# Work moved across three borders of a four-phase transformer kernel: inputs normalised in the phase before, last stores among the next phase's loads, keys and queries one head later

## The edit

The latents and context of the first turn of the projections are loaded, measured and normalised in the MLP's last turn, into the places of its buffers `H` and `HS`; the first two pieces of the weights go into its `staging`, and the constants are loaded there too. The wait for the store of the MLP's last rows is moved into the projections, which now have a place in `R` for each of the other four pieces. The last turn's stores of queries and keys are issued in the cross attention: queries at its start, the two sides of the keys behind the first head's loads. GpSimd's split of the output weights moves from the start of that phase behind its second head. In the attention, keys 4 and 5 and queries 4 and 5 stand one head later. Cut to its core:

```diff
@@ -152,7 +152,8 @@
 
 
     plan = {1: [("y", 0)], 2: [("y", 1)], 3: [("k", 2)], 4: [("q", 2)], 5: [("y", 2)], 6: [("y", 3)], 7: [("k", 3)], 8: [("q", 3)],
-            9: [("x", 0), ("x", 1)], 10: [("x", 2), ("x", 3)], 11: [("k", 4)], 12: [("q", 4)], 13: [("k", 5)], 14: [("q", 5)]}
+            9: [("x", 0), ("x", 1)], 10: [("x", 2), ("x", 3)], 12: [("k", 4)], 13: [("q", 4)], 14: [("k", 5)], 15: [("q", 5)]}
+
     def schedule(behind, ahead):
 
         order = []
...
@@ -823,6 +824,11 @@
 
         bank = [ctx.enter_context(nc.psum_tensor(f"m_bank{k}", [P, 512], F32)) for k in range(8)]
 
+        SLOTS = 4
+        H = sb("H", [P, TT, E])
+        HS = sb("HS", [P, TT, E])
+        staging = sb("staging", [P, SLOTS // 2, SW])
+        R = sb("R", [P, TT, E])
         w1_h = sb("w1_h", [P, FT, FF], F32R)
         w1_l = sb("w1_l", [P, FT, FF], F32R)
         w2_h = sb("w2_h", [P, GT, E], F32R)
...
@@ -927,6 +927,13 @@
                     sp.wait_ge(hs_ready, i * TT + TT)
                     sp.wait_ge(rh_ready, i * TT + TT)
                     sp.dma_start(H[:, :, :], rows(h_d, i + 1)).then_inc(h_loaded, 16)
+                else:
+                    n = f"x{FT - 1}"
+                    sp.wait_ge(full[bank_of(n)], count(n, B - 2))
+                    ahead["load_context"](sp)
+                    sp.wait_ge(rh_ready, i * TT + TT)
+                    ahead["load_latents"](sp)
+                    ahead["load_first_weights"](sp)
                 sp.wait_ge(x1_ready, i * TT + TT)
                 sp.dma_start(rows(x1_d, i), R[:, :, :]).then_inc(x1_stored, 16)
 
...
-            sp.wait_ge(x1_stored, 16 * B + 1)
             sp.wait_ge(mask_stored, 16)
...
+                    if g == 9 and ends:
+                        ahead["norm"]["power"](pool, 0)
...
+                    if ends:
+                        for k in {7: range(0, TT), 8: range(TT, 2 * TT)}.get(g, ()):
+                            ahead["measure"](dve, k, 0)
+                        if g == 9:
+                            ahead["norm"]["aggregate"](dve, 0)
+                        for k in {11: range(0, TT), 12: range(TT, 2 * TT)}.get(g, ()):
+                            ahead["scale"](dve, k, 0)
...
+def projection_inputs(nc, sem, keep, a, x1_d, ctx_d, w_loaded):
...
+        XL = sb("XL", [P, TT, E])
+        XC = sb("XC", [P, TT, E])
+        first = sb("first_weights", [P, 2, 2 * H2 * D2])
...
+    def load_latents(sp):
+        sp.dma_start(XL[:, :, :], rows(x1_d, 0)).then_inc(x_loaded, 16)
+
+    def load_context(sp):
+        sp.dma_start(XC[:, :, :], rows(ctx_d, 0)).then_inc(ctx_loaded, 16)
+
+    def load_first_weights(sp):
+        for k in range(2):
+            sp.dma_start(first[:, k, :], a['L0_xattn_W_kv'][k * P:(k + 1) * P, :]).then_inc(w_loaded[k], 16)
+        for dst, src in consts:
+            sp.dma_start(dst, src, allow_slow_non_contiguous=True).then_inc(loaded, 16)
...
+    def measure(dve, k, i):
+        if k == 0:
+            dve.wait_ge(x_loaded, i * 16 + 16)
+        elif k == TT:
+            dve.wait_ge(ctx_loaded, i * 16 + 16)
+        X, t = tiles[k]
+        norm["measure"](dve, X[:, t, :], k, i)
+
+    def scale(dve, k, i):
+        X, t = tiles[k]
+        norm["apply"](dve, X[:, t, :], X[:, t, :], k, i).then_inc(xn_ready, 1)
...
+        EARLY = 2
+        LATER = 4
+        stage = R[:, 0:LATER * SW // W, :].rearrange("p n w -> p (n w)").rearrange("p (s n) -> p s n", s=LATER)
...
-            flat = stage[:, s % SLOTS, :]
+            flat = first_weights[:, s, :] if s < EARLY else stage[:, s - EARLY, :]
...
+        def last_queries(sp):
+
+            n = f"rT{FT - 1}"
+            sp.wait_ge(free[bank_end(n)], count_end(n, 0) + 1)
+            store_queries(sp, B - 1)
+
+        def last_keys(sp, side):
+
+            n = f"rT{(side + 2) * FT - 1}"
+            sp.wait_ge(free[bank_end(n)], count_end(n, 0) + 1)
+            store_keys(sp, B - 1, side)
...
-            for dst, src in consts:
-                sp.dma_start(dst, src, allow_slow_non_contiguous=True).then_inc(loaded, 16)
-            sp.dma_start(XL[:, :, :], rows(x1_d, 0)).then_inc(x_loaded, 16)
-            sp.dma_start(XC[:, :, :], rows(ctx_d, 0)).then_inc(ctx_loaded, 16)
             for s, (src, hi, _) in enumerate(pieces):
-                if s >= SLOTS:
-                    sp.wait_ge(w_split, s - SLOTS + 1)
-                sp.dma_start(staged(s, hi), src).then_inc(w_loaded[s % SLOTS], 16)
+                if s >= EARLY:
+                    sp.dma_start(staged(s, hi), src).then_inc(w_loaded[s], 16)
+            sp.wait_ge(x1_stored, 16 * B + 1)
...
-            n = f"rT{FT - 1}"
-            sp.wait_ge(free[bank_end(n)], count_end(n, 0) + 1)
-            store_queries(B - 1)
-            for side in range(2):
-                n = f"rT{(side + 2) * FT - 1}"
-                sp.wait_ge(free[bank_end(n)], count_end(n, 0) + 1)
-                store_keys(B - 1, side)
             sp.wait_ge(ctx_loaded, 16 * B)
...
-                act.wait_ge(w_loaded[s % SLOTS], 16 * (loads[s % SLOTS] + s // SLOTS + 1))
+                if s == len(pieces) - EARLY:
+                    act.wait_ge(x1_stored, 16 * B + 1)
+                    act.wait_ge(w_split, EARLY)
+                act.wait_ge(w_loaded[s], 16 * (loads[s] + 1))
...
-            for k in range(2 * TT):
-                measure(k, 0)
-            norm["aggregate"](dve, 0)
-            for k in range(2 * TT):
-                scale(k, 0)
             for s, (_, hi, lo) in enumerate(pieces):
+                if s == len(pieces) - EARLY:
+                    dve.wait_ge(x1_stored, 16 * B + 1)
                 dve.wait_ge(w_rounded, s + 1)
                 dve.tensor_tensor(lo, staged(s, hi), hi.bitcast(F32), ALU.subtract).then_inc(w_split, 1)
...
-            for dst, src in consts:
-                sp.dma_start(dst, src, allow_slow_non_contiguous=True).then_inc(loaded, 16)
             projections_stored(sp, B - 1)
+            last_queries(sp)
...
                         heads["load_queries_and_keys"](sp, b, h, m % 2)
                         heads["load_masked_keys"](sp, b, h, m % 2)
+                        if work is first and m == 0:
+                            last_keys(sp, 0)
+                            for dst, src in consts:
+                                sp.dma_start(dst, src, allow_slow_non_contiguous=True).then_inc(loaded, 16)
                     elif what == "o" and k == KT - 1:
                         sp.wait_ge(olow_ready, head_count(i, m) + 1)
                         heads["load_values"](sp, b, h, m % 2)
+                        if work is first and m == 0:
+                            last_keys(sp, 1)
                         if work is first and m == 1:
...
+            def split_weights():
+
+                pool.wait_ge(w_loaded, 32)
+                projections_stored(pool, B)
+                pool.tensor_copy(w_f32, w_int.bitcast(I32)).then_inc(w_whole, 1)
+                for f in range(FT):
+                    pool.tensor_copy(wo_h[:, f, :], w_out[:, f, :]).then_inc(wo_rounded, 1)
+                    pool.wait_ge(wo_rounded, f + 1)
+                    pool.tensor_tensor(wo_l[:, f, :], w_out[:, f, :], wo_h[:, f, :].bitcast(F32), ALU.subtract).then_inc(wo_split, 1)
+                pool.wait_ge(loaded, 16 * len(consts))
...
+                        if work is first and m == 1:
+                            split_weights()
...
```

More of the change, by code:

```diff
@@ L805, in attention_phase, with mlp_phase @@
     return after, [(len(pieces) - s + STAGES - 1) // STAGES for s in range(STAGES)]
-def mlp_phase(nc, sem, banks, x, h_d, norm2_w, mlp_w1, mlp_b1, mlp_w2, mlp_b2, ident, mask_d, rows_d, mask_stored, x1_d):
+def mlp_phase(nc, sem, banks, x, h_d, norm2_w, mlp_w1, mlp_b1, mlp_w2, mlp_b2, ident, mask_d, rows_d, mask_stored, x1_stored, ahead, x1_d):
     RING = 4
@@ L835, in mlp_phase @@
         mask = sb("mask", [B, L], F32R)
[L836 to L839, removed]
+        squares = sb("squares", [P, E], BF16)
         ss = sb("ss", [P, TT])
@@ L847, in mlp_phase @@
         g_l = sb("g_l", [P, RING, L], F32R)
-        SLOTS = 4
-        staging = sb("staging", [P, SLOTS // 2, SW])
         stage = [buf.rearrange("p (s n) -> p s n", s=2)[:, s, :] for buf in
@@ L871, in mlp_phase @@
         x1_ready = sem("m_x1_ready")
-        x1_stored = sem("m_x1_stored")
         block = ctx.enter_context(nc.Block())
@@ L943, in _ @@
             norm["prepare"](pool)
+            ahead["norm"]["prepare"](pool)
             pool.wait_ge(preset, 1)
@@ L1146, in _, with sb @@
             turn(B - 1, False, True)
-    return after, [n + (len(pieces) - s + SLOTS - 1) // SLOTS for s, n in enumerate(loads)]
-def projection_phase(nc, sem, banks, x1_d, ctx_d, a, ident, q_d, k_d, v_d, stored, heads):
+    return after, [n + (len(pieces) // SLOTS if s < SLOTS else 0) for s, n in enumerate(loads)]
+def projection_inputs(nc, sem, keep, a, x1_d, ctx_d, w_loaded):
+    ln_g = keep("p_ln_g", [P, 2, FT])
```

(96 more changed lines are left out.)

## The computation

```python
def block1(x):                       # 16 heads of 32
    h = x + cosformer_attn(rmsnorm(x, norm1_w), qkv_w, qkv_b, out_w, out_b)
    return h + gelu(rmsnorm(h, norm2_w) @ mlp_w1 + mlp_b1) @ mlp_w2 + mlp_b2

def block2(x, latents, mask):        # called with x = ctx_1024, latents = x1; 8 heads of 64
    xn = layernorm(x, ln_x_g, ln_x_b)
    ln = layernorm(latents, ln_l_g, ln_l_b)
    q = ln @ W_q
    kv = concatenate([xn @ W_kv, ln @ W_kv], axis=1)
    k, v = kv[..., :INNER], kv[..., INNER:]
    sim = einsum('bhid,bhjd->bhij', rmsnorm(q, q_gamma) * SCALE, rmsnorm(k, k_gamma))
    attn = softmax(where(full_mask, sim, neg))
    return einsum('bhij,bhjd->bhid', attn, v) @ W_out + b_out

x = _layernorm(x + block1(x))
x = _layernorm(x + block2(ctx_1024, x, mask))
x = _layernorm(x + ffn(x, w_int8, weight_scale, bias))
```

## The kernel as it stood

| what | value |
|---|---|
| time, median of 3 | 3308.62 us (3306.91 to 3312.48) |
| profiled execution | 3307.44 us, its span 3305.6 us |
| mean granted TensorE clock | 0.954 |
| busy TensorE | 2924.7 us, 88% of the span |
| busy VectorE | 1896.8 us, 57% |
| busy ScalarE | 1623.4 us, 49% |
| busy GpSimd | 1417.7 us, 43% |
| DMA | 353.95 MB, mean 107 GB/s |

### Its profile

How to read it: one execution, slowest core, us unless ns; L and a number is a source line. 1 busy time by engine, 2 the same in 40 slices (tenths; PEclk the granted TensorE clock), 3 DMA queues, 4 the chain that set the end, 5 groups by cost and what they waited for, 6 DMA issues and landing times. The chain is left out here.

```text
span 3305.6 us, 45359 instructions
## 1 busy us (share of the span) xinstructions
PE 2924.7 (88%) x14112; PEld 2369.9 (72%) x14112; DVE 1896.8 (57%) x3155; ACT 1623.4 (49%) x2870; POOL 1417.7 (43%) x1096
## 2 busy tenths in 40 slices
PE   6889889887699999999499999959898998888984
PEld 5777777776588887888378888847677777766773
DVE  4566565665422212222356676558778788787784
ACT  5666666666311111111145455447656666566561
POOL 3677676677142333333144444410333343243232
PEclk9999999998799999999799999979999999999997
DMA  4334333333410001110227767866344344434441
GB/s 131 87 89 111 98 93 90 93 88 87 150 51 26 16 35 38 38 38 26 89 105 204 198 192 203 233 168 151 103 122 124 115 119 121 120 109 129 124 116 53
DMA packets 224328, 353.95 MB, mean 107 GB/s; under 512 B 28009, under 2 KB 95729, under 8 KB 224258
## 3 DMA queue, kind: packets, MB, share of 16 engines
q1 hardware_dynamic: 224258, 353.07, 37.9%
HBM read 193.58 MB, written 109.07 MB: 92 GB/s over the span
## 5 line engine op out<-in xcount | busy, mean ns | idle before, releaser
L459 POOL TENSOR_TENSOR a_pT_l<-a_pT,a_pT_h 128x512 fp32r<-128x512 f32 (+1 forms) x384 | 418.7, 1120 | 201.1 <-ACT a_pT_h L554 201.1
L2033 ACT ACTIVATE c_pT_h<-c_ps 128x512 fp32r<-128x512 f32 x512 | 304.3, 596 | 231.7 <-PE c_ps L2197 218.8
L2081 DVE TENSOR_TENSOR c_pT_l<-c_ps,c_pT_h 128x512 fp32r<-128x512 f32 x512 | 340.4, 683 | 77.2 <-ACT c_pT_h L2033 76.7
L1009 ACT ACTIVATE m_g_f<-m_bank,m_b 128x512 f32<-128x512 f32 x128 | 88.0, 688 | 573.1 <-PE m_bank L134 573.1
L1060 DVE CAST m_g_h<-m_g_f 128x512 fp32r<-128x512 f32 x128 | 71.1, 560 | 498.8 <-ACT m_g_f L1009 498.8
L2075 DVE TENSOR_REDUCE c_nmax<-c_ps 128x1 f32<-128x1024 f32 x260 | 315.9, 1215 | 62.0 <-PE c_ps L2190 62.0
L953 POOL TENSOR_TENSOR m_g_l<-m_g_f,m_g_h 128x512 fp32r<-128x512 f32 x128 | 167.8, 1313 | 396.9 <-DVE m_g_h L1060 396.9
L2197 PE MATMUL c_ps<-identity,c_pr 128*128 128x128 f32 x2048 | 317.4, 279 | 18.8 <-DVE c_pT_l L2081 8.9
L2023 ACT ACTIVATE c_pr<-c_ps,c_nmax 128x1024 f32<-128x1024 f32 x260 | 289.6, 1114 | 71.2 <-DVE c_nmax L2075 69.2
L2197 PEld LDWEIGHTS c_ps<-identity,c_pr 128*128 128x128 f32 x2048 | 256.2, 143 | 93.6 <-DVE c_pT_l L2081 15.6
L2206 PE MATMUL c_ps<-c_pT_l,c_VS 128*128 128x512 f32 x512 | 232.0, 453 | 81.6 <-DVE c_pT_l L2081 61.9
(11 more groups left out here) (244 smaller groups left out, 7348.5 us busy)
## 6 DMA issues: line engine op xcount, KB each, us to landing
c_KS<-k_halves SPq DMA_DIRECT2D x67, 512.0 KB
c_VS<-v_halves SPq DMA_DIRECT2D x66, 512.0 KB, 4.6
v_halves<-p_V SPq DMA_DIRECT2D x16, 2048.0 KB, 7.2
c_QS<-q_halves SPq DMA_DIRECT2D x67, 256.0 KB
c_KM<-k_halves SPq DMA_DIRECT2D x67, 256.0 KB
a_QS<-a_q_h SPq DMA_DIRECT2D x256, 64.0 KB, 2.0
a_KS<-a_k_h SPq DMA_DIRECT2D x256, 64.0 KB, 2.0
k_halves<-p_kT_h SPq DMA_DIRECT2D x32, 512.0 KB, 7.8
```

The costliest lines, as they stand in the source:

```text
L459: pool.tensor_tensor(pT_l[:, m % 2, piece(j)], pT[:, m % 2, piece(j)], pT_h[:, m % 2, piece(j)].bitcast(F32), ALU.subtract).then_inc(pl_re ...
L2033: act.activation(pT_h[:, (m * KT + k) % RING, :], bank[bank_of(n)], ACT.Copy).then_inc(ph_ready, 1)
L2081: dve.tensor_tensor(pT_l[:, slot, :], bank[bank_of(n)], pT_h[:, slot, :].bitcast(F32), ALU.subtract)\
```

## Measured

The kernel now needs 1.7% less time.

The changed kernel takes 3251.16 us, median of 4 runs (3247.09 to 3253.39), beside 3309.18 us for the kernel before on the same chip. The ratio is 0.9826, 95% interval 0.9814 to 0.9837: 58.0 us less. The profiled run's busy time of TensorE fell only from 2924.7 to 2921.8 us, while its span fell from 3305.6 to 3248.4. So most of what went was standstill of TensorE.

The account below looks back on a forecast made before the run. The prediction took the kernel as bound by TensorE, busy 88% of its span, with the change acting where it stands still. Opening 25, border 16 and attention 14 summed to 55 us less, giving 3254 us, range 3241 to 3268.

Parts of the forecast that it names:

- The opening of the projections: Start of the projections: weights split by about 1625, products starting near 1631.5, 25 us less.
- The border to cross attention: Projections to cross attention: with twelve stores moved behind it, the phase starts near 2180.4, 18 us less.
- The stall: Cross attention's second head: 2 us taken off because the moved stores share the queue with the first heads' loads.
- The attention: Seven attention turns: of 2.9 us waited by the first key product, 2 us kept per turn, 14 us in all.
- The prediction's own exchange: Attention: key product stops waiting 2.9 us for low parts; that head's scores instead wait for banks; 2 us kept per turn.
- The way to the other side: Attention: empty head 11 keeps clock low, 8 us lost per turn; about 3321 us; slower by over 0.2%: chance 0.02.
- its 56 and 10 us: Slower case: 8 us lost in each of seven attention turns, plus a 10 us stall behind the stores.

## Review

### Why the prediction was right

The prediction was 3254 us, from 3241 to 3268; 3251.16 us were measured. **The main cause is TensorE standing still less at three places**, as predicted: in the attention, at the opening of the projections, and at the border to cross attention. The span fell by 57.2 us, TensorE's busy time by only 2.9. Two of the places were undone alone: with the attention's keys and queries put back the kernel took 3270.3 us, so that move is worth 19.1 us of 58.0; with the last stores put back it took 3264.3 us, so those are worth 13.1 us. The rest, some 26 us by the times, is the opening, whose stretch is 22.8 us shorter in the traces; it was not undone as a whole.

**The opening of the projections: predicted 25 us, measured 22.8.** From the MLP's last store to the last low part of the latents, 42.8 us became 20.0. The predicted reasons are seen in the traces: two of six weight pieces are there beforehand, the others are requested from 1.2 us behind the store on and not from 10.8, and the normalisation no longer stands on VectorE ahead of the weight splits. One more was not named: in the kernel before the last two pieces had no place and were requested only 28.2 us behind the store, after the first splits; now they leave 2.9 us behind it. With the normalisation alone put back, every piece still having its place, the kernel took 3254.9 us, 3.8 more and not clear of the scatter, and that path was 5.8 us longer in the trace. So most of the gain came with the loads: their earlier start, their order and the places. No run tells these apart. The term was 2 us too large because the prediction let the weights land sooner than they did: 6.2 us passed from request to first rounding, beside the MLP's 1 MB store. With the phase made to wait for that store, they took 3.4 us, and the wait, 3.9 us longer at the border, cost 2.3 us in the trace and nothing that the times show. The two are nearly exchangeable.

**The border to cross attention: predicted 18 us less 2, measured 18.4 less 4.5.** The wait of TensorE ahead of the first scores fell from 20.8 to 2.4 us, since a phase starts when SyncE too has issued its last transfer. Of the twelve stores of the last turn, four were issued while VectorE still worked; the eight of the keys followed its end (2179.68) one by one, until 2197.7. The stall was a term sized at half: VectorE may not write the second head's output until the key stores have landed, and stood still for 3.5 us there. That the stores are the cause was shown: with them put back, cross attention took 1107.5 us from its first scores to the end, beside 1107.0 before the change and 1111.5 with them moved.

**The attention: predicted 14 us, measured 21.6 to the MLP's first transpose, and 19.1 by the times.** This is the mis-sized term. The prediction kept 2 us of standstill in each of seven turns and put the clock at nothing. In six turns TensorE is idle 12.4 us less, 2.1 us a turn, and busy 5.9 us less for the same matmuls, 1.0 us a turn. So the standstill has the size that was forecast, and what was left out is the clock.

That the standstill has this size is partly luck, for it is made up otherwise. The prediction's own exchange gave little: the key product's wait for the input's low parts (2.9 us) became waits of 2.0 and 0.16 us of the scores ahead of it. Most came from the other end of the turn, which the prediction didn't count: head 15 now has a product, and a wait of 1.5 us a turn for GpSimd's low parts, 9.2 us in six turns, is gone. Over six turns the waits for the input's low parts lost 17.1 us, and those for VectorE's copies out of the score banks grew from 15.1 to 27.7.

The clock is seen in the first key product, before and in the change (stretch, us, then for each of five engines the busy us and instructions, TensorE first; then the granted clock, DMA share and GB/s; an instruction that only reaches into the stretch is counted too):

```profile
503.00:507.58 4.58, 4.58 (x13) 3.65 (x14) 3.20 (x5) 0.82 (x2) 0.36 (x1) 0.65 0.27 63
```

```profile
492.69:495.76 3.07, 3.07 (x14) 2.48 (x14) 3.07 (x6) 2.56 (x5) 3.07 (x3) 1.00 0.09 20
```

Behind the wait of 2.9 us it ran at a mean clock of 0.65, a mixture of the levels 1.2 and 2.4 GHz, and took 4.6 us; so it was in all seven turns of the kernel before. In the turn shown of the changed kernel, behind a wait of 2.0 us and with one more output product and a part of the scores ahead of that wait, it had the full clock and took 3.1. The Trainium skill ("TensorE: Matmul & The Clock Gate", Part 1: The HAM clock gate) says that "the default state is throttled, and activity releases the throttle". The rows agree with it: the drop follows standstill and the rise follows work.

But the length of the wait just ahead doesn't decide the level alone. In two of the changed kernel's seven turns the same product, behind the same work and the same waits, ran slow again, and so it did in five of seven turns in a kernel with head 15 left empty. Here are one such turn of the change, then one of that kernel:

```profile
588.46:593.08 4.62, 4.62 (x15) 3.61 (x15) 3.42 (x7) 2.56 (x5) 4.41 (x4) 0.63 0.05 13
```

```profile
511.72:516.36 4.64, 4.64 (x14) 3.65 (x14) 3.44 (x7) 2.55 (x5) 4.40 (x4) 0.63 0.06 14
```

What decides it is not shown. Five turns at the full clock, at 1.5 us each, are 7.5 us, and the six turns that hold them gained 5.9 us of busy time in all.

**What two further tables of products say of this explanation.** With head 15 left without a product again and two products behind head 13, the kernel took 3289.6 us, where 3259.5 was expected; with only the last query product moved to head 15 and head 14 left empty, it took 3293.1 us, where 3264 was expected. The old table put back took 3270.3. So the 3.0 us that a turn gained can't be divided into one share for the keys' wait and one for the filled head: both half-way tables are worse than the old one. The first pays mostly in standstill, 9.6 us more in six turns than the old table, with a wait of 2.3 us behind the doubled head, and its last query product runs slow behind that wait (4.7 to 4.9 us instead of 3.2). The second pays mostly in clock: 14.5 us more busy time in six turns at 0.92 beside 0.95. Its first key product took 5.9 us in six of seven turns, and its last query product 4.5 to 4.8 us in all seven, where the old table has 3.2. Why is not settled.

The way to the other side, that an empty head 11 would lower the clock and cost 8 us in each turn, did not come about: the clock over the six turns rose from 0.95 to 0.96. (Its sum was off as well: with the gains of the two borders kept, its 56 and 10 us give about 3332 us and not 3321.) The two half-way tables show that this kind of loss exists in this kernel: 2.5 and 3.1 us a turn above the old table.

### What to carry to other kernels

At a border between phases, look at what the slowest issuer still does behind the last computation: stores that only have to land before a later writer can be issued after the border, and loads the next phase needs first should be requested ahead of it; price the transfers by what shares the DMA engines then. In a tightly interleaved loop, count all places where a moved product fills or opens a gap, and read the granted clock of the products behind each gap as well as the gap, in every turn: one turn is not a sample of all. Half of a rearrangement can be worse than none, as both halves tried here were, so it is measured as a whole.

### What the hardware showed unexpectedly

- Behind a wait of 2.9 us a product of 13 matmuls ran at a granted clock of 0.65 and took 4.6 us instead of 3.1 us. Behind a wait of 2.0 us, with the same work ahead, it ran at 1.00 in five turns of the changed kernel and at about 0.63 in two.
- In six turns of 2497 or 2498 matmuls, TensorE's busy time went from 521.0 to 540.5 us with nothing but the position of three products changed.
- The first of four weight pieces of 512 KB was usable 6.2 us after its request with a 1 MB store under way, and 3.4 us after it when that store had landed.
